# Recommendation tower on one core: three buffers for table parts, casts ahead of copies, interleaved found copies, Grams and pair copies in pieces

**Profile.** The page is one execution under the profiler, slowest core; times in us unless marked ns, Lnnn a source line. Parts: engine busy times, 40 slices in busy tenths (PEclk is TensorE's granted clock), DMA queues, the critical chain, the costliest instruction groups (busy, mean ns, idle before and its releaser), DMA issues.

```text
span 147.4 us, 3653 instructions
## 1 busy us (share of the span) xinstructions
PE 116.2 (79%) x1600; PEld 100.8 (68%) x1600; DVE 75.2 (51%) x148; ACT 55.6 (38%) x113; POOL 69.4 (47%) x68
## 2 busy tenths in 40 slices
PE   7984999549968399799835558599985799849993
PEld 7962788337756378578635458598983799749992
DVE  2599874099099796949000655730203921208410
ACT  3325044920851804251270645603213803108211
POOL 3777778778787788787777775000000000000000
PEclk9999699978999959999977655999998799996999
DMA  2989884545695382111112222000000000000000
GB/s 53 288 275 336 300 319 117 210 155 187 228 361 196 59 331 57 36 53 40 53 53 58 60 58 57 1 0 4 0 4 4 0 0 0 4 4 4 0 0 1
DMA packets 5521, 14.63 MB, mean 99 GB/s; under 512 B 1537, under 2 KB 1793, under 8 KB 5378
## 3 DMA queue, kind: packets, MB, share of 16 engines
q1 hardware_dynamic: 3458, 10.21, 20.3%
q0 software_dynamic: 2048, 4.20, 9.8%
HBM read 14.40 MB, written 0.00 MB: 98 GB/s over the span
## 4 chain that ended last, share of the span: by engine, by line
PE 60%; DVE 15%; issue 13%; ACT 8%; DMA 3%; SPq 1%
PE gram L264 26%; PE gram L297 9%; PE mlp L318 8%; DVE pairs L190 6%; ACT embed L494 6%; DVE onehot L418 6%; PE mlp L329 5%; PE gram L250 4%; PE turned L282 4%; PE mlp L315 3%; DMA consts<-in_consts 3%; DVE lo L404 2%; ACT hi L485 1%; PE mlp L337 1%; DVE w_bottom L453 0%
## 5 line engine op out<-in xcount | busy, mean ns | idle before, releaser
L241 POOL DMA_INDIRECT rows<-in_cold,ids x64 | 69.2, 1081 | 21.5 <-issue 19.2
L264 PE MATMUL gram<-onehot,hi 128*128 128x512 f32 x96 | 41.4, 431 | 12.1 <-DVE onehot L418 5.1
L264 PE MATMUL gram<-onehot,lo 128*128 128x512 f32 x96 | 40.1, 418 | 0.0
L418 DVE TENSOR_SCALAR onehot<-hot_ids,consts 128x1024 fp32r<-128x1024 int16 (+1 forms) x52 | 34.5, 712 | 6.7 <-DMA consts<-in_consts 3.4
L264 PEld LDWEIGHTS gram<-onehot,hi 128*128 128x128 f32 x96 | 19.8, 206 | 18.3 <-DVE lo L404 11.7
L190 DVE COPY pairs<-gram 30x128 f32<-30x128 f32 (+4 forms) x64 | 18.1, 283 | 26.5 <-PE gram L297 25.6
L190 ACT COPY pairs<-gram 30x128 f32<-30x128 f32 (+4 forms) x64 | 16.5, 258 | 19.1 <-PE gram L297 18.3
L297 PE MATMUL gram<-embed 128*30 128x30 f32 x1024 | 13.3, 212 | 13.1 <-issue 9.8
L264 PEld LDWEIGHTS gram<-onehot,lo 128*128 128x128 f32 x96 | 19.8, 206 | 4.1
L297 PEld LDWEIGHTS gram<-embed 128*30 128x30 f32 x1024 | 12.3, 124 | 14.4 <-issue 13.5
L404 DVE TENSOR_TENSOR lo<-raw,hi 128x1024 fp32r<-128x1024 f32 (+2 forms) x12 | 14.5, 1216 | 12.4 <-ACT hi L485 12.3
(11 more groups left out here) (18 smaller groups left out, 37.9 us busy)
## 6 DMA issues: line engine op xcount, KB each, us to landing
raw<-in_hot SPq DMA_DIRECT2D x6, 512.0 KB, 5.8
raw<-in_hot SPq DMA_DIRECT2D x4, 640.0 KB, 4.2
hot_ids<-in_hot_ids SPq DMA_DIRECT2D x5, 256.0 KB, 6.0
rows<-in_cold,ids POOLq DMA_INDIRECT x64, 3.1
w_pairs<-in_w_pairs SPq DMA_DIRECT2D x1, 1024.0 KB, 6.4
raw<-in_hot SPq DMA_DIRECT2D x2, 256.0 KB, 4.0
w_bot<-in_w_bot SPq DMA_DIRECT2D x1, 512.0 KB, 6.7
w<-in_w SPq DMA_DIRECT2D x1, 512.0 KB, 5.5
```

What stands on the lines that cost most here:

```text
L241: pool.indirect_dma_start(out=rows[:, t % 2, c, :], out_offset=None, in_=cold_in[c], in_offset=bass.IndirectOffsetOnAxis(ap=ids[:, t * len ...
L264: last = pe.matmul(gram[h % 2][:, f * B:(f + 1) * B], part[:, c % HILO, at:at + D], onehot[:, (KT_AT[h] + kt) % ONE, f, :], start=(kt == 0 ...
L418: dve.tensor_scalar(onehot[:, u % ONE, 0:n, :], hot_ids[:, a:a + n, :], consts[:, row:row + 1], None, ALU.is_equal).then_inc(onehot_ready, 1)
```

**Timings so far.**

| what | before |
|---|---|
| three runs, median (lowest to highest), us | 150.39 (147.91 to 151.08) |
| profiled execution, us | 149.25 |
| its span, us | 147.4 |
| busy in the span, us: TensorE, VectorE, ScalarE, GpSimd | 116.2, 75.2, 55.6, 69.4 |
| first table matmul, end of the last one, us from the start | 7.97, 72.85 |
| Grams of tiles 0 and 1, us from the start | 76.06 to 89.88 |
| pause of TensorE in its table matmuls, us | 12.1 |
| mean granted clock, 8 to 76 us and 76 to 90 us | 0.91 to 0.92, 0.62 |

**Task.**

```python
# 27 tables, 512 samples, D = 128; ids (512, 27)
e = stack([tbl_f[ids[:, f]] for f in range(27)], axis=1)      # (512, 27, 128)
x = einsum('bfd,bgd->bfg', e, e)[lower triangle]              # 351 pairs a sample
h = concat([bottom, x, bottom], axis=1)                       # (512, 607)
h = maximum(h @ W_top1 + b_top1, 0)                           # 512 wide
h = maximum(h @ W_top2 + b_top2, 0)                           # 256 wide
y = h @ W_top3                                                # (512, 1)
```

**Change tried.**

`hi` and `lo` get three slots instead of two, the one-hot ring eight tiles instead of six. ScalarE issues the first two table chunks, the identity comes apart from the other constants, and loads change order. From chunk 2 on VectorE splits each chunk before it makes its one-hot tiles. ScalarE does the casts ahead of the found copies, and a found copy walks samples first and tables second (before: tables first). The first tile's bottom matmuls go ahead of the Grams. `grams` comes in two calls and `take_pairs` becomes `take_over` and `take_under`, with quads and relus between them. A path for one-hot tiles on ScalarE is added, with no tile given to it (`ONE_BY_ACT` is empty).

```diff
-RAW, HILO, ONE = 3, 2, 6
+RAW, HILO, ONE = 3, 3, 8
+ONE_BY_ACT = [()] * NH
@@ sync
             sp.dma_start(ids[:, :], ids_in).then_inc(ids_loaded, 16)
+            sp.dma_start(consts[:, :], consts_in).then_inc(consts_loaded, 16)
             load_hot_ids(0)
-            sp.dma_start(consts[:, :], consts_in).then_inc(consts_loaded, 16)
-            load_chunk(0)
-            load_chunk(1)
+            load_chunk(2)
             load_hot_ids(1)
-            load_chunk(2)
+            sp.dma_start(ident[:, :], ident_in).then_inc(ident_loaded, 16)
...
@@ tensor
-            def grams(t):
+            def grams(t, half):
...
-                for g in range(QUAD):
+                for g in range(half * QUAD // 2, (half + 1) * QUAD // 2):
...
-            warm(14, 1)
+            warm(10, 1)
...
+            for m in range(M1):
+                layer1_bottom(0, m)
             turn(7)
-            grams(0)
-            grams(1)
+            grams(0, 0)
+            grams(0, 1)
+            grams(1, 0)
+            grams(1, 1)
+            turn(8)
+            turn(9)
             layer1(0, range(M1))
-            turn(8)
             layer2(0)
-            turn(9)
+            turn(10)
             layer3(0)
-            layer1(1, range(2))
-            turn(10)
-            layer1(1, range(2, 4))
+            layer1(1, range(M1))
             turn(11)
             layer2(1)
-            grams(2)
+            grams(2, 0)
             layer3(1)
             turn(12)
+            grams(2, 1)
+            turn(13)
             warm(6, 1)
             layer1(2, range(M1))
-            turn(13)
+            turn(14)
             layer2(2)
-            turn(14)
+            warm(4, 1)
             layer3(2)
-            warm(6, 1)
             turn(15)
-            grams(3)
-            warm(14, 0)
+            grams(3, 0)
+            grams(3, 1)
+            warm(16, 0)
@@ vector
-            for c in range(NC):
-                if c % 2 == 0:
-                    onehots(c)
-                    split(c)
-                else:
-                    split(c)
-                    onehots(c)
+            onehots(0)
+            split(0)
+            split(1)
+            onehots(1)
+            for c in range(2, NC):
+                split(c)
+                onehots(c)
...
-            take_pairs(0)
-            take_pairs(1)
+            take_over(0)
+            take_under(0)
+            take_quad(8)
+            take_over(1)
             relu1(0, 0)
             relu1(0, 2)
-            take_quad(8)
+            take_under(1)
...
@@ scalar
-                        last = act.copy(embed[:, :, slots[0]:slots[0] + n].rearrange("d s f -> d f s"),
-                                        gram[h % 2][:, k * B:(k + n) * B].rearrange("d (f s) -> d f s", f=n))
+                        last = act.copy(embed[:, :, slots[0]:slots[0] + n],
+                                        gram[h % 2][:, k * B:(k + n) * B].rearrange("d (f s) -> d s f", f=n))
...
+            for c in range(2):
+                act.dma_start(raw[:, c, 0:chunk_cols(c)], hot_in[0][c]).then_inc(raw_loaded[c], 16)
             take_hi(0)
             take_hi(1)
             take_hi(2)
+            act.wait_ge(consts_loaded, 16)
+            take_hi(3)
+            take_hi(4)
             take_found(0)
-            take_hi(3)
-            take_quad(0)
-            take_hi(4)
-            take_quad(1)
-            take_found(1)
             take_hi(5)
             take_hi(6)
+            take_quad(0)
+            take_found(1)
...
-            take_pairs(0)
-            take_pairs(1)
+            take_over(0)
+            take_under(0)
+            take_quad(9)
+            take_over(1)
             relu1(0, 1)
             relu1(0, 3)
+            take_under(1)
...
```

More of the change, by code:

```diff
@@ L58 @@
 assert sorted(FEATURE.values()) == list(range(F)) and all(k * VP == ROWS_OF[h[0][0]] for k, h in zip(KT, HOT))
-C_IDENT, C_ROW, C_B1, C_B2, C_W3 = 0, {8: P, 10: P + 8}, P + 18, P + 18 + M1, P + 18 + M1 + M2
-C_ALL = C_W3 + M2
+C_ROW, C_MINUS, C_ONE = {8: 0, 10: 8}, {8: 18, 10: 26}, 36
+C_B1, C_B2, C_W3, C_ALL = 37, 37 + M1, 37 + M1 + M2, 37 + M1 + 2 * M2
+ONE_BY_ACT = [()] * NH
 def pair_rows():
@@ L76, in pair_rows, with build_dlrm @@
     return rows
-def build_dlrm(nc, ids_in, hot_ids_in, hot_in, cold_in, bottom_in, w_pairs_in, w_bot_in, w2_in, consts_in, out):
+def build_dlrm(nc, ids_in, hot_ids_in, hot_in, cold_in, bottom_in, w_pairs_in, w_bot_in, w2_in, consts_in, ident_in, out):
     with ExitStack() as ctx:
@@ L90, in build_dlrm @@
         consts = sb("consts", [P, C_ALL])
-        ident = consts[:, C_IDENT:C_IDENT + P]
         b1, b2, w3 = consts[:, C_B1:C_B1 + M1], consts[:, C_B2:C_B2 + M2], consts[:, C_W3:C_W3 + M2]
+        ident = sb("ident", [P, P])
         ids = sb("ids", [P, TILES * len(COLD)], mybir.dt.int32)
@@ L98, in build_dlrm @@
         onehot = sb("onehot", [P, ONE, 2, B], F32R)
+        distance = sb("distance", [P, 2, B])
         rows = sb("rows", [P, 2, len(COLD), D])
@@ L126, in build_dlrm @@
         consts_loaded = sem("consts_loaded")
+        ident_loaded = sem("ident_loaded")
         hot_ids_loaded = [sem(f"hot_ids_loaded{h}") for h in range(NH)]
@@ L137, in build_dlrm @@
         lo_ready = sem("lo_ready")
-        onehot_ready = sem("onehot_ready")
+        onehot_by_dve = sem("onehot_by_dve")
+        distance_ready = sem("distance_ready")
+        onehot_by_act = sem("onehot_by_act")
         looked_up = sem("looked_up")
@@ L171, in dve_quads, with dve_onehots, act_onehots @@
             return sum(k < i for k in DVE_QUADS)
+        def dve_onehots(u):
+            return sum(KT_AT[h] + kt < u for h in range(NH) for kt in range(KT[h]) if kt not in ONE_BY_ACT[h])
+        def act_onehots(u):
+            return sum(KT_AT[h] + kt < u for h in range(NH) for kt in ONE_BY_ACT[h])
         def chunk_cols(c):
@@ L217, in _ @@
             load_chunk(5)
+            load_hot_ids(4)
+            load_hot_ids(5)
+            load_chunk(6)
             sp.dma_start(w_bot[:, :, :].rearrange("p k n -> p (k n)"), w_bot_in).then_inc(w_bot_loaded, 16)
-            load_chunk(6)
-            load_hot_ids(4)
             load_chunk(7)
+            load_chunk(8)
             sp.dma_start(bottomT[:, :], bottom_in).then_inc(bottom_loaded, 16)
-            load_chunk(8)
-            load_hot_ids(5)
             load_chunk(9)
-            sp.dma_start(w_pairs[:, :, :].rearrange("p j n -> p (j n)"), w_pairs_in).then_inc(w_pairs_loaded, 16)
             load_chunk(10)
             load_chunk(11)
+            sp.dma_start(w_pairs[:, :, :].rearrange("p j n -> p (j n)"), w_pairs_in).then_inc(w_pairs_loaded, 16)
             sp.dma_start(w2[:, :, :].rearrange("p k n -> p (k n)"), w2_in).then_inc(w2_loaded, 16)
@@ L259, in look_up @@
                     kt = c % 2 * KC[h] + k
-                    pe.wait_ge(onehot_ready, KT_AT[h] + kt + 1)
+                    if kt in ONE_BY_ACT[h]:
+                        pe.wait_ge(onehot_by_act, act_onehots(KT_AT[h] + kt + 1))
+                    else:
+                        pe.wait_ge(onehot_by_dve, dve_onehots(KT_AT[h] + kt + 1))
                     for f in range(n):
@@ L281, in turn @@
                     pe.wait_ge(gathered[t % 2][c], (t // 2 + 1) * 16)
-                    last = pe.transpose(turned_part(i, k), rows[:, t % 2, c, :], ident)
+                    last = pe.transpose(turned_part(i, k), rows[:, t % 2, c, :], ident[:, :])
                 last.then_inc(quad_turned, 1)
-            def grams(t):
[L286 to L290, removed]
-                else:
-                    pe.wait_ge(pairs_by_dve, t - 1)
-                    pe.wait_ge(pairs_by_act, t - 1)
-                for g in range(QUAD):
+            def grams(t, half):
+                if half == 0:
+                    pe.wait_ge(quad_by_act, act_quads((t + 1) * NG))
+                    if dve_quads((t + 1) * NG):
+                        pe.wait_ge(quad_by_dve, dve_quads((t + 1) * NG))
+                    if t < 2:
+                        pe.wait_ge(found_taken, NH)
+                    else:
+                        pe.wait_ge(pairs_by_dve, t - 1)
+                        pe.wait_ge(pairs_by_act, t - 1)
+                for g in range(half * QUAD // 2, (half + 1) * QUAD // 2):
                     for q in range(NQ):
@@ L298, in grams, with layer1_bottom @@
                                          start=True, stop=True)
-                last.then_inc(gram_ready, 1)
+                if half == 1:
+                    last.then_inc(gram_ready, 1)
+            def layer1_bottom(t, m):
+                pe.matmul(h1_ps(m), w_bottom[:, m * P:(m + 1) * P], bottomT[:, t * P:(t + 1) * P],
+                          start=(m < 2), stop=False, skip_group_check=True)
             def layer1(t, ms):
@@ L314, in layer1 @@
                         pe.wait_ge(h1_by_act, 2 * t + 1)
```

(158 more changed lines are left out.)

**After the run.** The edit saved 11.3% of the run time.

| what | before | after |
|---|---|---|
| median of three runs (lowest to highest), us | 150.39 (147.91 to 151.08) | 131.73 (131.39 to 132.04) |
| ratio, 95% interval | | 0.887 (0.876 to 0.897) |
| profiled execution and its span, us | 149.25, 147.4 | 131.73, 129.9 |
| table matmuls, from and to, us | 7.97 to 72.85 | 8.52 to 57.27 |

What follows compares the result with a forecast made beforehand. TensorE and VectorE bound the kernel in turn up to 72.85 us, then VectorE would bound the table stage. Savings of 12, 1, 2 and about 1 us, in all 16, take 150.4 to 134.5 us, between 129.5 and 141.

Steps and rivals of the forecast that it cites:

- 12 us out of the table stage: Table matmuls: most pauses should go, so the last table matmul ends near 61 us instead of 72.85, 12 us less.
- 4 us out of what follows: Behind the table matmuls: last two found copies 1 us less, way to the next Grams 2 us, later 1 us.
- The mechanism: Table stage: VectorE waited 12.3 us for casts behind found copies or for a slot; most waits should go.
- TensorE's waits for low halves: Table matmuls: part of TensorE's 12.1 us of pauses, laid to ScalarE's late casts behind the low halves.
- the third slot: Table stage: with casts first and eight one-hot tiles, it should remove most waits; no size of its own was given.
- The rival that the forecast priced at 154 us: Found copies twice as long hold back casts and Grams, the last two adding 3 us: 154 us; chance of slower 0.02.
- The bound: Table stage: VectorE bounds next, 34.5 us of one-hot tiles and 14.5 of low halves, not done before 55 us.
- The 48 us of work: Table stage, TensorE: 192 table matmuls about 44 us and eight transposed quads some 3.5 more, 48 of 65 us.
- The clock: Table stage, TensorE: besides 12.1 us of pauses, the rest of the time went at a lowered clock; no gain was given.
- 2 us less up to the Grams of tile 2: Behind the Grams of tile 1: VectorE copies one set of pairs before the first relu, not all; 2 us less.
- 1 us less later: Later in the kernel: quads and warm-up moved into waits give about 1 us.
- 1 us less for the last found copies: Behind the table matmuls: interleaved copies cost nearer 1.1 us than 1.9; the last two lie on the path, 1 us less.

**Why the prediction was right, and which of its steps failed.**

It said 134.5 us, between 129.5 and 141, by taking 12 us out of the table stage and 4 us out of what follows; the kernel took 131.73 us. Between the two profiles the table stage gave 16.1 us and the rest 1.4, so the sum is nearer than its parts, whose errors partly cancel.

**The mechanism held in the main.** The forecast was that the pauses in the table matmuls would go, since casts stood behind found copies. They went: TensorE's 11.5 us of pauses between its first and last table matmul became none, and VectorE's 12.3 us of waiting for casts became 0.0. The main cause of the gain is the order of work on two engines that take instructions one after the other: ScalarE casts ahead of its copies, VectorE makes the low half ahead of the one-hot tiles. With these two orders (and the transposes' places, which moved with them) put alone into the kernel before, the table stage took 50.95 us instead of 64.88, against 48.75 with the whole change, and the whole kernel 135.95 us, where the kernel before took 147.38 in runs beside it. Undone one at a time, ScalarE's order (with the transposes' places) cost 5.0 us and VectorE's (with the ring) 3.4 us, each less than it would cost as the only cause.

**VectorE's order was not in it.** The forecast laid TensorE's waits for low halves to late casts alone. In the trace late casts made the two pauses that end with a one-hot tile (5.1 us); the three that end with a low half (6.4 us, one of which the profile puts down to nothing) stand where VectorE made one-hot tiles ahead of a low half whose cast was done. (The delay of an earlier cast carries into the second of them.) With VectorE's new order, which the forecast doesn't name, these are gone; with the old one put back, and the ring of six, three pauses ahead of even chunks return, 3.0 us together.

**Named beside it, but small:** the third slot, 2.0 us when taken away, and the longer ring, which was not tried apart from VectorE's order. The rival that the forecast priced at 154 us, found copies made slower by reading two tables in turn, was wrong: they became quicker, 1.2 us instead of 1.9. Yet with the old walk put back, VectorE still waited for no cast and the kernel took 131.40 us, so the quicker copy is not what freed the casts.

**The bound was misread.** The forecast had VectorE as the next bound, done not before 55 us with the last chunk's matmuls still behind, and put the last table matmul near 61 us. VectorE was done at 53.41 us: it started at 5.97 us and took 47.4 us, not the 49 of the forecast, as neighbouring instructions overlap by some 0.1 us in the trace, which the sum of the two groups counts twice. And the last chunk's matmuls had begun at 52.69 us, since they need only its low half and its first one-hot tile. TensorE, without a pause, set the end at 57.27 us. The 48 us of work that the forecast counted for TensorE measured 48.75.

**The clock was named but left out of the sum.** Of the 16.1 us, 4.7 are matmuls that ran quicker. In the kernel before, the sixteen table matmuls behind the pauses of 2.10 and 3.83 us took 5.47 and 5.29 us, where sixteen without a pause ahead take 3.67; the twenty behind the pause of 2.93 us took 6.46, where twenty take 4.58. That is 5.3 us; behind the pauses of 1.26 and 1.34 us at most 0.3 each were lost. The changed kernel loses 1.7 us in the same way, behind the wait of 3.09 us ahead of its first table matmul. The mean granted clock in the stage rose from 0.92 to 0.97, that is, less time at the lower of its two levels (1.2 instead of 2.4 GHz). The Trainium skill ("TensorE: Matmul & The Clock Gate", "What's actually happening") has the clock throttled by default and released by activity; these rows agree. Whether other executions of the kernel before lose as much behind the same pauses stays open, as one was traced.

**Behind the tables** the forecast had 2 us less up to the Grams of tile 2, 1 us less later and 1 us less for the last found copies. The first measured 1.1, the last 0.9. The middle one failed: from the Grams of tile 2 to the end the kernel needs 1.1 us more. There, TensorE fills the 4.83 us in which it waits for the pairs of tile 2 with transposes and warm-up matmuls. In the kernel before, this filling went at a mean clock of 0.65 and lasted until 0.87 us before the first layer, which then took 4.73 us at 1.00 (stretch and length, busy us and count by engine, clock, DMA share, GB/s):

```profile
113.04:117.87 4.83, 3.96 (x20) 3.25 (x19) 4.54 (x17) 4.39 (x17) 0.00 (x0) 0.65 0.02 3
117.87:122.60 4.73, 4.73 (x42) 4.73 (x43) 1.37 (x3) 0.37 (x1) 0.00 (x0) 1.00 0.00 0
```

In the changed kernel the filling, a little shorter, went at 1.00 and was over 2.92 us before the layer, which ran at a mean clock of 0.73 and took 6.35 us, 1.6 us more:

```profile
94.87:99.70 4.83, 1.91 (x17) 1.72 (x17) 4.55 (x17) 4.59 (x17) 0.00 (x0) 1.00 0.01 3
99.70:106.05 6.35, 6.35 (x42) 6.35 (x43) 1.37 (x3) 0.51 (x2) 0.00 (x0) 0.73 0.00 0
```

A pause of 2.9 us stands there in all five profiles with the new order behind the tables; the layer took 6.1 to 6.4 us in three of them and 4.7 in two. In the three profiles with the old order the pause was 0.9 to 1.3 us and the layer took 4.7 us in each. So behind the longer pause the clock fell in some profiles and not in others, and the time moves by up to 1.6 us with it.

With everything behind the tables put back in its old order the kernel took 133.77 us, so these pieces gave 1.5 to 2 us in all. In that profile the way from the Grams of tile 1 to those of tile 2, where the forecast had 2 us, was 2.8 us longer, so the size of that step lies between 1.1 and 2.8. Whether more filling there would win back the 1.6 us was not tried.

**What to carry to other kernels.**

When an engine that feeds the bound one does several kinds of work in program order, put what the bound engine waits for next ahead of what nobody waits for yet; this took 64.88 us of table matmuls to 50.95 (the whole kernel from 147.38 us, in runs beside it, to 135.95) with no buffer added, while a third buffer was worth 2 us. The instruction that ends a pause need not be the one that made it: look at what stood ahead of it on its engine, and whether its input was ready. When summing pauses, add the slower matmuls behind the long ones (1.6 to 1.9 us behind each of over 2 us here), and let a consumer that is fed tile by tile start before its feeder is done. When moving filler work about, look at how long the bound engine then idles and at the clock of the stretch behind.

**What the runs showed of the hardware.**

A found copy that writes two neighbouring values at each step is nearly as quick as one that writes single values at as many places, so each value costs half. ScalarE's groups, shapes kept apart, of before and then of after (count, busy us, mean ns):

```profile
L494 ACT COPY embed<-gram 128x1024 f32<-128x1024 f32 x6 | 12.5, 2120 | 6.8 <-PE gram L264 6.8
...
L494 ACT COPY embed<-gram 128x512 f32<-128x512 f32 x2 | 2.3, 1158 | 0.7 <-PE gram L264 0.7
```

```profile
L528 ACT COPY embed<-gram 128x1024 f32<-128x1024 f32 x6 | 7.3, 1242 | 3.9 <-PE gram L279 3.9
...
L528 ACT COPY embed<-gram 128x512 f32<-128x512 f32 x2 | 2.3, 1134 | 0.0
```

The copies of one table, 512 values a partition, are unchanged at 1.15 us; those of two tables, 1,024 values, went from 2.12 to 1.24 us, and with the old walk put back into the changed kernel they took 2.17 us again. The walk orders reading and writing alike; as the new one reads its two tables by turns and is quicker all the same, the writing is the likelier reason, but the two were not tried apart. The Trainium skill ("SBUF — State Buffer", the note on cachelines under "Door 1: The DMA port swizzle") says that full bandwidth needs at least two accesses to the same 16-byte line. The rows agree with that, though no run varied the step itself.

In both traces the Grams are cut by pauses of 1 to 2.2 us for which the profile names no releaser, 9.8 us in all before and 8.4 after; the change left them. From the changed kernel's TensorE timeline:

```profile
63.97 2.03 PE L313 MATMUL gram<-embed 128*30 128x30 f32 x128 [1.00 <-issue]
67.92 1.82 PE L313 MATMUL gram<-embed 128*30 128x30 f32 x128 [1.92 <-issue]
```

Two traits point to a cause. Between two of them in a row stand 127 or 128 Grams, with a weight load each. And each of the ten ends 1.3 to 1.5 us after a transfer of some 16 KB has landed on the DMA queue that the page lists as "q8 instruction" (12 transfers, 0.20 MB); the three ahead of the pauses that end at 63.97, 67.92 and 71.64 us landed at about 62.5, 66.5 and 70.1 us. So TensorE seems to wait there for its own next instructions. That is a reading of the traces; no run changed it.
